# GAT attention on one Trainium2 core: weights stationary and a ones column in the moving operand, instead of Wh stationary and sums on GpSimd

## What was changed

`e` (the weights) becomes the stationary operand, 128 x 128 for each of ten pairs of node block and head, and Wh of the head with a column of ones (129 columns) the moving one. The accumulator then holds nodes x features, with the denominator in column 128. `wsum` and its GpSimd sums, the products with `ones`, the transposes and the copies of the accumulator are gone. Two accumulators of four PSUM banks alternate between chunks; the loop over chunks is written out in Python, the first stages of a chunk are done within the last group of the one before, and VectorE finishes a chunk after the first five tiles of the next.

```diff
--- before.py
+++ after.py
@@ -1264,46 +1264,48 @@
 def gat_phase(nc, io, dr):
     CH = RING * P
-    SLOT = 2 * BANK
+    F1 = P + 1
     place = [(k, h, 2 * k + h) for k in range(RING) for h in range(2)]
     with Phase(nc, "ga") as ph:
-        ct, e, wh = ph.sb("ct", [P, RING, CH]), ph.sb("e", [P, RING, 2, CH]), ph.sb("wh", [P, RING, D])
+        ct, e, wh = ph.sb("ct", [P, RING, CH]), ph.sb("e", [P, RING, 2, CH]), ph.sb("wh", [P, RING, 2, F1])
         srow = ph.sb("srow", [P, 4, N])
         t1, t2 = ph.sb("t1", [P, TILES, 2]), ph.sb("t2", [P, TILES, 2])
-        wsum, agg = ph.sb("wsum", [P, 2, CH]), ph.sb("agg", [P, 2, CH])
         xin, own_wh, res = ph.sb("xin", [P, RING, D]), ph.sb("own_wh", [P, RING, D]), ph.sb("res", [P, RING, D])
-        den, empty, ones = ph.sb("den", [P, 2 * RING]), ph.sb("empty", [P, 2 * RING]), ph.sb("ones", [P, 1])
+        den, empty = ph.sb("den", [P, 2 * RING]), ph.sb("empty", [P, 2 * RING])
         zb = ph.sb("zb", [P, BANK], BF16)
-        ident, made = transposer(nc, ph)
-        acc, back_ps, den_ps = ph.ps("acc", [P, 2 * SLOT]), ph.ps("back_ps", [P, 3, BANK]), ph.ps("den_ps", [P, BANK])
+        acc = ph.ps("acc", [P, 2, 4, BANK])
         ct_in = [ph.sem(f"ct_in{u}") for u in range(RING)]
         wh_in = [ph.sem(f"wh_in{u}") for u in range(RING)]
-        s_in, t_in, scaled, r_ready, z_ready, e_ready, p_ready, p_used, w_used = (
-            ph.sem(n) for n in ("s_in", "t_in", "scaled", "r_ready", "z_ready", "e_ready", "p_ready",
-                                "p_used", "w_used"))
-        x_in, own, summed, agg_ready, den_ready, turned, res_ready, stored, res_free, passed, opened, own_free, cleared = (
-            ph.sem(n) for n in ("x_in", "own", "summed", "agg_ready", "den_ready", "turned", "res_ready", "stored",
-                                "res_free", "passed", "opened", "own_free", "cleared"))
+        s_in, t_in, scaled, r_ready, z_ready, e_ready, p_ready, p_used = (
+            ph.sem(n) for n in ("s_in", "t_in", "scaled", "r_ready", "z_ready", "e_ready", "p_ready", "p_used"))
+        x_in, own, summed, finished, stored, opened, own_free, passed = (
+            ph.sem(n) for n in ("x_in", "own", "summed", "finished", "stored", "opened", "own_free", "passed"))
         block = ph.block()
         countT = dr["countT"][0:CELLS, :].rearrange("(d s) a -> d (s a)", s=N)
-        UNITS = 2 * TILES
-        def skewed(eng, c, skew, ahead, behind):
-            for t in range(skew):
+        def spot(c, n):
+            return acc[:, c % 2, n // 3, n % 3 * F1:(n % 3 + 1) * F1]
+        def skewed(eng, c, skew, ahead, behind, between=None):
+            for t in range(skew if c == 0 else 0):
                 ahead(c, t, t)
-            with eng.Fori(0, GROUPS - 1) as i:
+            for u in range(RING):
+                ahead(c, u + skew, (u + skew) % RING)
+                behind(c, 0, u, u)
+            if between:
+                between(c)
+            with eng.Fori(1, GROUPS - 1) as i:
                 for u in range(RING):
                     ahead(c, i * RING + u + skew, (u + skew) % RING)
                     behind(c, i, i * RING + u, u)
             for u in range(RING):
                 if u + skew < RING:
                     ahead(c, (GROUPS - 1) * RING + u + skew, u + skew)
+                elif c < GROUPS - 1:
+                    ahead(c + 1, u + skew - RING, u + skew - RING)
                 behind(c, GROUPS - 1, (GROUPS - 1) * RING + u, u)
         @block.sync
@@ -1311,56 +1313,32 @@
             with nc.allow_non_contiguous_dma(reason="a vector of nodes to columns"):
                 sp.dma_start(t1[:, :, :], dr["wh"][:, 258:260].rearrange("(t p) h -> p t h", p=P)).then_inc(t_in, 16)
             sp.dma_start(srow[:, :, :], dr["q"][0:4, :].unsqueeze(0).to_broadcast([P, 4, N])).then_inc(s_in, 16)
-            with sp.Fori(0, GROUPS) as c:
+            sp.wait_ge(opened, 2)
+            for c in range(GROUPS):
                 with sp.Fori(0, GROUPS) as i:
                     for u in range(RING):
-                        n = c * TILES + i * RING + u
-                        sp.wait_ge(p_used, n * 2 + 2)
-                        sp.dma_start(ct[:, u, :], rows_of(countT, i * RING + u)[:, bass.ds(c * CH, CH)]).then_inc(ct_in[u], 16)
-                        sp.dma_start(wh[:, u, :], rows_of(dr["wh"], i * RING + u)[:, 0:D]).then_inc(wh_in[u], 16)
+                        sp.wait_ge(p_used, i * RING + (c * TILES + u + 1))
+                        sp.dma_start(ct[:, u, :], rows_of(countT, i * RING + u)[:, c * CH:(c + 1) * CH]).then_inc(ct_in[u], 16)
+                        sp.dma_start(wh[:, u, :, 0:P], rows_of(dr["wh"], i * RING + u)[:, 0:D].rearrange("p (h f) -> p h f", h=2))\
+                            .then_inc(wh_in[u], 16)
         @block.gpsimd
         def _(pool):
-            make_identity(nc, pool, ident, made)
-            pool.sem_inc(w_used, RING)
-            def store(c):
-                pool.wait_ge(res_ready, c + 2)
-                pool.sem_inc(passed, 1)
-                pool.dma_start(dr["x3"][bass.ds(c * CH, CH), :].rearrange("(k p) f -> p k f", p=P), res[:, :, :]).then_inc(stored, 16)
-            def chunk(c, first):
-                if not first:
-                    pool.wait_ge(den_ready, c)
-                    pool.sem_inc(passed, 1)
-                nc.gpsimd.memset(wsum[:, :, :], 0.0).then_inc(cleared, 1)
-                if not first:
-                    store(c - 1)
+            def load(c):
                 pool.wait_ge(own_free, c + 1)
                 pool.sem_inc(passed, 1)
-                pool.dma_start(xin[:, :, :], dr["x2"][bass.ds(c * CH, CH), :].rearrange("(k p) f -> p k f", p=P)).then_inc(x_in, 16)
-                pool.dma_start(own_wh[:, :, :], dr["wh"][bass.ds(c * CH, CH), 0:D].rearrange("(k p) f -> p k f", p=P)).then_inc(x_in, 16)
-                pool.wait_ge(cleared, c + 1)
+                at = slice(c * CH, (c + 1) * CH)
+                pool.dma_start(xin[:, :, :], dr["x2"][at, :].rearrange("(k p) f -> p k f", p=P)).then_inc(x_in, 16)
+                pool.dma_start(own_wh[:, :, :], dr["wh"][at, 0:D].rearrange("(k p) f -> p k f", p=P)).then_inc(x_in, 16)
+            load(0)
+            for c in range(GROUPS):
+                pool.wait_ge(finished, c + 1)
                 pool.sem_inc(passed, 1)
-                with pool.Fori(0, GROUPS) as i:
-                    for u in range(RING):
-                        n = c * TILES + i * RING + u
-                        pool.wait_ge(p_ready, n + 1)
-                        pool.wait_ge(w_used, n + RING)
-                        pool.sem_inc(passed, 1)
-                        nc.gpsimd.tensor_tensor(wsum[:, :, :], wsum[:, :, :], e[:, u, :, :], ALU.add).then_inc(w_used, 1)
-                if not first:
-                    pool.wait_ge(stored, c * 16)
-                pool.sem_inc(res_free, 1)
-            chunk(0, True)
-            with pool.Fori(1, GROUPS) as c:
-                chunk(c, False)
-            store(GROUPS - 1)
+                pool.dma_start(dr["x3"][c * CH:(c + 1) * CH, :].rearrange("(k p) f -> p k f", p=P), res[:, :, :]).then_inc(stored, 16)
+                if c + 1 < GROUPS:
+                    load(c + 1)
             pool.wait_ge(stored, GROUPS * 16)
         @block.scalar
@@ -1369,59 +1347,48 @@
             act.wait_ge(s_in, 16)
             def ahead(c, t, u):
+                act.wait_ge(p_used, t + (c * TILES + 1))
+                act.sem_inc(passed, 1)
                 for h in range(2):
-                    n = c * UNITS + t * 2 + h
-                    act.wait_ge(p_used, n + 1)
-                    if h == 0:
-                        act.wait_ge(w_used, c * TILES + t + 1)
-                    act.sem_inc(passed, 1)
-                    nc.scalar.activation(e[:, u, h, :], srow[:, 2 + h, bass.ds(c * CH, CH)], ACT.Identity,
-                                         bias=t2[:, bass.ds(t, 1), h]).then_inc(r_ready, 1)
+                    last = nc.scalar.activation(e[:, u, h, :], srow[:, 2 + h, c * CH:(c + 1) * CH], ACT.Identity,
+                                                bias=t2[:, bass.ds(t, 1), h]).then_inc(r_ready, 1)
             def behind(c, i, t, u):
-                act.wait_ge(z_ready, c * UNITS + t * 2 + 2)
+                act.wait_ge(z_ready, t * 2 + (c * TILES * 2 + 2))
                 nc.scalar.activation(e[:, u, :, :], e[:, u, :, :], ACT.Exp).then_inc(e_ready, 1)
-            with act.Fori(0, GROUPS) as c:
+            for c in range(GROUPS):
                 skewed(act, c, 2, ahead, behind)
         @block.vector
         def _(dve):
-            nc.vector.memset(ones[:, :], 1.0)
             nc.vector.memset(zb[:, :], 0.0).then_inc(opened, 1)
-            dve.sem_inc(agg_ready, 1)
+            nc.vector.memset(wh[:, :, :, P:F1], 1.0).then_inc(opened, 1)
             dve.sem_inc(own_free, 1)
-            dve.sem_inc(res_ready, 1)
             dve.wait_ge(t_in, 16)
```

(84 more changed lines are left out.)

## The program it belongs to

```python
Wh = (x @ W_w + W_b).reshape(N, H, D)          # H = 2 heads, D = 128
s = jnp.einsum('nhd,d->nh', Wh, a_src)
t = jnp.einsum('nhd,d->nh', Wh, a_dst)
e = jax.nn.leaky_relu(s[src] + t[dst], negative_slope=0.2)
m = jax.ops.segment_max(e, src, num_segments=N)
ex = jnp.exp(e - m[src])
denom = jax.ops.segment_sum(ex, src, num_segments=N)
alpha = ex / denom[src]
agg = jax.ops.segment_sum(alpha[:, :, None] * Wh[dst], src, num_segments=N)
h_prime = jnp.where(deg[:, None, None] > 0, agg, Wh)
...
x = x + _L1_gnn_ref(_layernorm(x, axis=-1), edge_index, L1_gnn_W_w, L1_gnn_W_b, L1_gnn_a)
```

## The kernel as it stood

| | before |
|---|---|
| device time, median of 3 runs | 9009.17 us (9007.6 to 9013.25) |
| profiled execution, own time | 9008.39 us |
| span of the profile | 9006.9 us |
| busy over the span | TensorE 80%, VectorE 46%, ScalarE 34%, GpSimd 21% |
| busy from 7850 to 8000 us (inside the GAT phase) | TensorE 88.45 us, weight loads 47.95 us, VectorE 140.84 us, ScalarE 65.19 us, GpSimd 85.48 us of 150 us |
| granted TensorE clock in the same stretch | 0.78 of full speed (0.75 to 0.80 from 7690 to 8440 us) |
| data moved in the same stretch | 87 GB/s |

### Its profile

One profiled execution on the slowest core, in us unless ns is written; L12 is line 12 of the kernel. 1 busy time (PEld: TensorE's weight loads), 2 busy tenths in 40 slices (PEclk: granted clock), 3 DMA queues, 4 the chain that ended last, 5 costly groups with the idle time before them and its releaser, 6 DMA issues. The chain is left out here.

```text
span 9006.9 us, 805795 instructions
## 1 busy us (share of the span) xinstructions
PE 7247.6 (80%) x364743; PEld 5750.2 (64%) x364754; DVE 4107.7 (46%) x20696; ACT 3076.9 (34%) x17349; POOL 1871.7 (21%) x1135
## 2 busy tenths in 40 slices
PE   3333339989999999999999999999999950556578
PEld 1000014548888889999999999999999940233356
DVE  3444400034444444444444444444444446899622
ACT  2222300103333344444444444444444422444222
POOL 1666630000666610000000000000000010555300
PEclk7555569989999999999999999999999975777689
DMA  5111147644111100000000000000000036323110
GB/s 211 5 5 5 3 129 268 245 151 188 0 0 0 0 0 0 0 0 0 0 0 0 0 0 0 0 0 0 0 0 0 0 132 133 114 86 91 60 57 21
DMA packets 250359, 428.66 MB, mean 48 GB/s; under 512 B 157208, under 2 KB 201072, under 8 KB 227076
## 3 DMA queue, kind: packets, MB, share of 16 engines
q1 hardware_dynamic: 110372, 304.92, 10.7%
q0 software_dynamic: 126768, 75.13, 5.9%
q10 hardware_dynamic: 13184, 48.21, 1.3%
HBM read 320.58 MB, written 107.57 MB: 48 GB/s over the span
## 5 line engine op out<-in xcount | busy, mean ns | idle before, releaser
L1072 PE MATMUL sc_HI<-sc_H,sc_V 128*32 128x24 f32 x100096 | 1949.2, 190 | 13.0 <-issue 4.3
L1072 PE MATMUL sc_LO<-sc_H,sc_V 128*32 128x24 f32 x100096 | 1943.9, 194 | 6.4 <-DVE sc_H L1037 3.8
L1072 PEld LDWEIGHTS sc_LO<-sc_H,sc_V 128*32 128x32 f32 x100096 | 1531.5, 109 | 455.7 <-DVE sc_H L1037 268.1
L1098 PE MATMUL sc_junk<-sc_warm 128*32 128x128 bf16 x20332 | 1655.3, 219 | 0.0
L1072 PE MATMUL sc_OG<-sc_H,sc_V 128*32 128x24 f32 x100096 | 1576.5, 193 | 7.8 <-issue 3.7
L1072 PEld LDWEIGHTS sc_HI<-sc_H,sc_V 128*32 128x32 f32 x100096 | 1539.7, 110 | 42.0 <-issue 14.3
L999 ACT ACTIVATE sc_AB<-sc_LO 128x2 f32<-128x2 f32 x3128 | 538.2, 172 | 2696.3 <-PE sc_LO L1072 2696.3
L1031 DVE TENSOR_TENSOR_SCAN sc_C<-sc_AB 128x2 f32<-128x2 f32 x3128 | 508.1, 162 | 1777.4 <-ACT sc_AB L999 1777.4
L1072 PEld LDWEIGHTS sc_OG<-sc_H,sc_V 128*32 128x32 f32 x100096 | 1298.5, 108 | 14.7 <-issue 14.3
L1098 PEld LDWEIGHTS sc_junk<-sc_warm 128*32 128x32 bf16 x20332 | 1240.1, 96 | 0.0
L323 POOL MEMSET ad_ident<- 128x128 f32 x1 | 0.2, 204 | 4076.3 <-POOLq L81 4076.3
(11 more groups left out here) (233 smaller groups left out, 9955.3 us busy)
## 6 DMA issues: line engine op xcount, KB each, us to landing
gc_cnt<-s_count SPq DMA_DIRECT2D x100, 1600.0 KB, 6.8
s_count<-n_zeros ACTq DMA_DIRECT2D x25, 1600.0 KB, 37.6
s_countT<-sc_zeros POOLq DMA_DIRECT2D x25, 1600.0 KB
mx_cnt<-s_count SPq DMA_DIRECT2D x25, 1600.0 KB, 6.7
ga_ct<-s_countT SPq DMA_DIRECT2D x125, 320.0 KB, 3.0
ga_wh<-s_wh SPq DMA_DIRECT2D x125, 128.0 KB, 2.8
n_x<-s_x SPq DMA_DIRECT2D x75, 128.0 KB, 2.1
ga_srow<-s_q SPq DMA_DIRECT2D x1, 6400.0 KB, 21.9
```

Source lines behind the costliest of these rows:

```text
L1072: last = nc.tensor.matmul(bank[32 * q:32 * q + 32, b // STEPS, col:col + W], V[:, k, c:c + 32], H[:, (b - 1) % SLOTS, k:k + 1].to_broadcas ...
L1098: nc.tensor.matmul(junk[0:32, 0:FW], warm[:, 0:32], warm[:, 0:FW], start=True, stop=True)
```

## Expected

TensorE was to set the pace at 4.1 us a tile; the old stage's 747 us less 523 us plus 8 us gave 232 us saved, so 8780 us. Predicted: 8785 us, 8 in 10 between 8730 and 8880.

## Measured

Run time went down by 3.9%.

| | before | after |
|---|---|---|
| device time, median | 9011.04 us | 8660.78 us (8658.58 to 8662.01) |
| ratio, 95% interval | | 0.961 (0.9598 to 0.9622) |
| span of the profile | 9006.9 us | 8660.4 us |
| first product on VectorE to the last (lines 1410, 1381) | 7677.2 to 8419.7 us | 7682.1 to 8079.4 us |

The median before is of the three runs above and one more. The kernel is 350 us faster, 3.9%; the forecast was 8785 us, and its range of 8730 to 8880 us does not hold the result. The two spans differ by 346.5 us, and 345.2 us of that lie between VectorE's first and last product with the counts (742.5 us before, 397.3 us after).

The account below looks back on a forecast made before the run.

Parts of the forecast that it names:

- GpSimd's sum slows VectorE's maxima: Attention stage: maxima cost VectorE 2.066 us each beside 3.30 us GpSimd sums, 0.87 us while GpSimd was idle.
- one maximum of 0.87 us: VectorE's maximum read as running while GpSimd was idle, taken as the price of both maxima of a tile after the change.
- the price of a pass on TensorE: Attention products: 205 ns a pass, the load hiding the product; 20 passes make 4.1 us a tile, 513 us for 125.
- 3.2 us for VectorE: VectorE's cost of a tile without the GpSimd sum: 2 x 0.87 + 1.48 us, no longer setting the pace.
- 523 us: TensorE's new attention stage: 513 us for 125 tiles and about 10 us of clearing products, against 747 us before.
- the 10 us for clearing the accumulators: TensorE's clearing products of five chunks, said to add about 10 us to the 513 us for the tiles.
- The last ending, priced at 8 us less: Only the last chunk's drain remains, shorter by the sums, turns and copies: about 8 us saved.
- a drain of 20 us a chunk would be hidden: Chunk ends: about 20 us from last product to the next chunk's first, hidden by the second accumulator except the last.
- VectorE's finishing work: VectorE's ending work at chunk ends, some 8 us a chunk, said to fit into TensorE's queue of five tiles.
- The fear that TensorE stays at its lower clock: Strongest way to be slower: 338 ns a pass, 6.8 us a tile, ending at about 9110 us; slower got 0.04.
- the milder 8870 us at the old mean clock: Attention stage: if TensorE's old mean clock stays, granted 0.75 to 0.80 on average, the time is about 8870 us.

## Looking back

### Why the prediction was wrong in its size

**That GpSimd's sum slows VectorE's maxima, and that its removal is what makes the kernel faster, was right, and it is the main cause.** With only the sum left out of the old kernel the time fell from 8995.7 to 8678.6 us, 317 us, against 353 us for the whole change beside a kernel before of 8997.5 us. With such a sum put back into the new kernel, on buffers of its own, 333 us came back. A maximum took 2.07 us at the mean before and 0.88 us after; two of them took 4.3 us beside a sum of 3.4 us and 1.67 us without one. A GpSimd operation that only writes does not do it: with GpSimd filling a buffer for 84% of the time, the longest maximum took 0.89 us. By the Trainium skill, "SBUF — State Buffer", section "Who interferes with whom", a VectorE instruction with two SBUF inputs contends with a GpSimd instruction that reads SBUF, not with one that only writes it. The traces agree, and they show that the wait is for the whole of the other operation: 4.3 us is the sum's 3.4 plus one maximum of 0.9. VectorE's ten copies out of PSUM, which read no SBUF, took 814 to 825 ns each, the first two of them beside a running sum.

The prediction read one maximum of 0.87 us as running while GpSimd was idle. In the trace it started 0.33 us ahead of a sum and was not held; the figure is right all the same, as the old kernel without the sum has 874 ns at the median and 885 at the most.

**The step that failed is the price of a pass on TensorE.** A pass is one of the two records of an f32 product, each with its own 128 x 128 weight load. The prediction took 205 ns for one with 129 columns, from ten one-column products that took 4.15 us for 20 passes and from transposes at 237 ns. Those rows are of a stretch where the granted clock was 0.50 to 0.54, near the lower level of 1.2 GHz, after TensorE had waited 2.1 us for the last sum, while the forecast expected the full clock. At the end of the last chunk of the same kernel the same 20 passes took 2.39 us at a granted clock of 1.00 (2.4 GHz), and the transposes 146 ns each at 0.84. The columns were not the error: passes of 129 columns took about 205 ns in the new kernel where the clock was 0.55, behind a chunk's end, and with a sum put back beside them 20 passes took 4.67 us at 0.50 and 2.50 us at 1.00. With all products doubled, so that TensorE had no gap, a pass took 112.5 ns. One column or 129 made little difference at the full clock, 120 and 112.5 ns; that the load, which both have, sets the spacing is inferred. The Trainium skill, "TensorE: Matmul & The Clock Gate", section "LDWEIGHTS (loading the stationary operand)", gives a load as its columns divided by 1.2, in ns, which makes an estimate of 107 ns for 128 columns. The two full-clock numbers agree with it to 5 and 12%; at a clock of 0.50 to 0.55 the 205 to 234 ns do not, and there the measurement decides.

**So the wrong engine was made the bound.** At 205 ns TensorE would need 4.1 us a tile and set the pace. It needed 2.50 us, and sat idle for 103 us of the stage; VectorE set the pace at 2.99 us. The prediction had 3.2 us for VectorE from adding durations; neighbouring records overlap by about 0.1 us, so three of them take 2.99. From TensorE's first attention product to its last the forecast had 523 us, and it was 400 us: 125 tiles at 1.11 us less are 139 us; the 10 us for clearing the accumulators fell into TensorE's idle time; against that stand 27 us of finishing work that was on the path. That last error makes up for a part of the others, and what is left is nearly all of the 124 us by which the forecast of 8785 us lies over the 8661 us measured. The last ending, priced at 8 us less, was 2.4 us shorter (16.4 and 14.0 us from TensorE's last attention product to the next phase's first load).

**That a drain of 20 us a chunk would be hidden, with VectorE's finishing work, held in part.** From the last product on VectorE before a chunk's end to the first one after it passed 22 us before, where a plain tile took 5.5, and 9.7 us after, where it takes 3.0. The 6.7 us above that are the finishing work, which stands on the path since VectorE sets the pace: a queue that TensorE holds hides nothing for the engine that is behind. Most of what was gained there did not come from alternating the accumulators. With one accumulator and each chunk finished at its own end, the stage grew by 13 us only; the old form without the sum was 27 us longer than the new one from the first to the last product, which holds the copies, one-column sums and transposes as well.

**The fear that TensorE stays at its lower clock did not come true.** It would have taken the time to 9110 us; the milder 8870 us at the old mean clock was given without its sum. In the new stage the granted clock was 0.90 to 1.00 from 7690 to 8050 us, with TensorE busy for 76 to 84% of the stretches, and it was near the lower level only for some microseconds at the stage's start (0.55 from 7683 to 7687 us) and behind a chunk's end. In the new kernel with the sum put back it was 0.77, with TensorE busy for 57%. In both VectorE set the pace, so the clock was not on the path.

What stays open: of the 34 us between the old kernel without the sum and the new one, 27 us lie between VectorE's first and last product, and 13 us are what one accumulator cost in the new form; how the rest divides over the copies, the one-column sums, the transposes and the last ending was not tried apart. Nor do the traces say by what order the two engines take turns: with the sum put back, one product was held to 5.48 us though its record starts 1.2 us ahead of the sum's.

### What to carry to other kernels

Before a duration of TensorE is used for a sum, read the granted clock of that very stretch, and look for the same instruction at the other level: the same row can differ by 1.7 times, as the 20 passes of 4.15 and 2.39 us do. Then compare the new price with every other engine's cost of a tile, since the answer to "which engine is behind" decides which work at the ends is hidden. When a two-input operation of VectorE has a wide spread between its least and its largest duration, look at what GpSimd reads at that time, whether or not they share data.

### What was not expected of the hardware

- A weight load of 192 ns and a product of 275 ns, by their own records, go through TensorE at one pair every 112.5 ns at the full clock (200 pairs in 22.50 us): neither record's duration is the price of the pair. At a granted clock of 0.50 the pair took 234 ns (20 in 4.67 us).
- The hold-up works both ways and reaches the products with the counts as well as the maxima: in the new kernel with the sum put back, where VectorE waits for nothing of GpSimd's, a sum took 2.88 us at the least and 4.08 us at the most, a product 1.47 to 5.48 us, a maximum 0.87 to 3.75 us.
- Fills on GpSimd with 84% busy time left VectorE's stage the same to about 1 us (398.5 against 397.4 us from first to last product).
